# A staging buffer of two slots in place of four, with its load issued one step ahead instead of three

## The chip, the cores and the metric

One core of one Trainium2 chip runs the whole program in one launch. The metric is device time in microseconds, the median of 3 runs. One more execution was recorded by the hardware profiler; times inside the kernel are read from it.

## The reference, cut to what matters

```python
x = x + _L0_xattn_ref(ctx_512, _layernorm(x), ...)   # graph attention, 4 x 512 rows
x = x + _L0_ffn_ref(_layernorm(x), ...)              # 8 experts, each row goes to 2
x = x + _L1_xattn_ref(_layernorm(x), ctx_512, ...)
x = x + _L1_ffn_ref(_layernorm(x), L1_ffn_w_gate, L1_ffn_w_up, L1_ffn_w_down)

# _L0_ffn_ref, the stage in which the change lies (512 columns, 352 hidden):
top_w, sel = jax.lax.top_k(x_flat @ gate_w.T, 2)
top_w = jax.nn.softmax(top_w, axis=-1)
h = jax.nn.silu(einsum('nd,efd->enf', x_flat, gate_proj)) * einsum('nd,efd->enf', x_flat, up_proj)
out = einsum('end,ne->nd', einsum('enf,edf->end', h, down_proj), tw)

# _L1_ffn_ref, whose weights (512 x 2048, 512 x 2048, 2048 x 512) are prepared in that stage:
h = silu(x @ w_gate) * (x @ w_up)
h = the 2 largest of each 4 neighbours of h, by magnitude, the others 0
out = h @ w_down
```

Everything is float32. The products keep that precision by splitting each factor into a rounded part (`hi`) and a remainder (`lo`) and adding three products (`product3`, lines L78 to L80): hi x lo, lo x hi, hi x hi.

## The kernel before

The stages run one after the other: graph attention and routing, the experts (`moe`), then the second attention and the last feed-forward layer (`ffn`). The change is in `moe`.

**The expert stage.** The rows are sorted by expert into 39 tiles of 128 rows (REAL = 39). Each engine has its own written-out order, `body(g, j, i)`, for tile g = 1 to 38, of which g = 1 to 28 run as a hardware loop with four bodies a turn (j = 0 to 3), and the rest unrolled. Tile 0 is worked ahead of the loop. Semaphores join the engines:

- TensorE, body g: gate product of tile g, transposes of the hidden rows of g-1 (`turn_hidden`), up product of g, transposes of the rows of g+1 (`turn_rows`), down product of g-1. The down product waits for the `lo` part of the hidden rows (`h_lo_done`, the tile `m_hT_lo`).
- ScalarE, body g: silu of g (L1660), `hidden_hi` of g-1 (L1664), `rows_hi` of g+1 (L1668), `result` of g-1 (L1673, the copy to `m_y`), and last `chunk_hi` of g (L1699). If g is the first tile of an expert, the gate and up weights of the next expert are rounded here (L1679).
- VectorE makes the `lo` parts (L1730, L1720, L1737) and the hidden product (L1726). GpSimd gathers the rows of tile g+3, makes the `lo` part of the down weights (L1567, at the first tile of an expert) and that of the chunk (`split_chunk`, L1573).

**The chunks.** Beside the experts this stage prepares the weights of the last layer: 32 chunks (CHUNKS) of 128 x 768 float32 (384 KB), one a step in g = 1 to 32. SP loads a chunk into `pre_raw`, ScalarE rounds it into `pre[:, k, 0]` (`chunk_hi`), GpSimd writes the remainder to `pre[:, k, 1]` (`split_chunk`), and SP stores both (768 KB) to `w_scratch` in DRAM (L1536). `pre` has two slots; ScalarE waits for the store of two steps before (`pre_kept`) and for the load (`pre_ld`). `pre_raw` has four slots. Three chunks are loaded ahead of the loop, and in body g SP loads the one that is cast in step g+3.

**SP's order** in body g: wait for the result of g-1, store it (256 KB, L1528); if the table says so (MORE), reload an expert: wait for the `lo` part of the gate and up weights of the expert just rounded, four loads (352 KB each, L57), wait for that of its down weights, three loads (256 KB each, L60); then `load_chunk` (L1542); then wait for `split_chunk` of g and store the chunk. All of these go to one queue. With these inputs SP reloads inside the loop in five bodies, g = 4, 8, 18, 21 and 26, and once ahead of it.

Of the kernel before, what the change touches and what calls it, by code (L numbers as in the profile page):

```python
# [12 lines left out]
F32 = mybir.dt.float32  # L13
# [3 lines left out]
ALU = mybir.AluOpType  # L17
# [3 lines left out]
P = 128  # L21
# [1415 lines left out]
def moe(nc, outer, dram):  # L1437
# [10 lines left out]
    with ExitStack() as ctx:  # L1448
# [22 lines left out]
        y_done = sem("m_y_done")  # L1471
        stored = [sem(f"m_stored{k}") for k in range(2)]
        gu_lo, dn_lo = sem("m_gu_lo"), sem("m_dn_lo")
        pre_raw = sb("pre_raw", [P, 4, CW])
        pre = sb("pre", [P, 2, 2, CW], F32R)
        pre_ld, pre_kept = ([sem(f"m_pre_{name}{k}") for k in range(n)] for name, n in (("ld", 4), ("kept", 2)))
        pre_hi, pre_lo = sem("m_pre_hi"), sem("m_pre_lo")
        gu_hi, dn_hi, ld_gu, ld_dn = rt["gu_hi"], rt["dn_hi"], rt["ld_gu"], rt["ld_dn"]

# [34 lines left out]
        with nc.Block() as block:  # L1514
            @block.sync
            def _(sp):
                def reload(e1):

                    sp.wait_ge(gu_lo, e1 + 1)
                    load_expert(sp, rt, dram, e1 + 1, down=False)  # L1520
                    sp.wait_ge(dn_lo, e1 + 1)
                    load_expert(sp, rt, dram, e1 + 1, gate_up=False)

                def body(g, j, i):
                    k = j % 2
                    sp.wait_ge(y_done, g + 2)
                    at = slice((g - 1) * P, g * P) if isinstance(g, int) else bass.ds((g - 1) * P, P)
                    sp.dma_start(rt["y_dram"][at, :], y[:, k, :]).then_inc(stored[k], 16)  # L1528
                    entry = table(sp, g)
                    with sp.If((entry & MORE) != 0):  # L1530
                        reload((entry & (NEXT - 1)).with_bounds(min_val=1, max_val=E - 2))
                    if not isinstance(g, int) or g + 2 < CHUNKS:
                        load_chunk(g, j, i)
                    if not isinstance(g, int) or g <= CHUNKS:
                        sp.wait_ge(pre_lo, g + 1)
                        sp.dma_start(chunk_pair(outer["w_store"], i, j), pre[:, k, :, :].bitcast(F32)  # L1536
                                     ).then_inc(pre_kept[k], 16)

                def load_chunk(g, j, i):
                    c = (j + 3) % 4  # L1540
                    sp.wait_ge(pre_lo, g)
                    sp.dma_start(pre_raw[:, c, :], chunk(dram["ffn"], i + (j + 3) // 4, c)).then_inc(pre_ld[c], 16)  # L1542

                sp.wait_ge(gu_lo, 1)
                load_expert(sp, rt, dram, 1, down=False)
                sp.wait_ge(dn_lo, 1)
                load_expert(sp, rt, dram, 1, gate_up=False)

                sp.dma_start(kd["wk_raw"][:, :], dram["wkT"]).then_inc(kd["loaded"], 16)
                sp.dma_start(kd["bk"][:, :], dram["bk"]).then_inc(kd["loaded"], 16)  # L1550
                sp.dma_start(kd["c_raw"][:, :], dram["ctxT"]).then_inc(kd["loaded"], 16)
                for k in range(2):
                    sp.sem_inc(stored[k], 16)
                    sp.sem_inc(pre_kept[k], 16)
                for c in range(3):
                    sp.dma_start(pre_raw[:, c, :], chunk(dram["ffn"], 0, c)).then_inc(pre_ld[c], 16)
                reload(1)
                pipeline(sp, body)
                sp.wait_ge(y_done, REAL + 2)
                sp.dma_start(rt["y_dram"][(REAL - 1) * P:REAL * P, :], y[:, 0, :]).then_inc(stored[0], 16)  # L1560

            @block.gpsimd
            def _(pool):
                def split_down(e1, at):

                    pool.wait_ge(dn_hi, e1 + 1)
                    pool.tensor_tensor(rt["dn_w_lo"][:, at], rt["raw_dn"], rt["dn_w_hi"][:, at].bitcast(F32),  # L1567
                                       ALU.subtract).then_inc(dn_lo, 1)

                def split_chunk(g, j):  # L1570
                    k = j % 2
                    pool.wait_ge(pre_hi, g)
                    pool.tensor_tensor(pre[:, k, 1, :], pre_raw[:, j, :], pre[:, k, 0, :].bitcast(F32), ALU.subtract  # L1573
                                       ).then_inc(pre_lo, 1)

                def body(g, j, i):
                    if not isinstance(g, int) or g + 3 < REAL:
                        pool.wait_ge(x_turned, g)
                        gather_rows(pool, rt, ident, g + 3, j % 4, got[j % 4], rt["index_ready"])
                    entry = table(pool, g)  # L1580
                    with pool.If((entry & NEXT) != 0):
                        split_down(number(entry), other(entry))
                    if not isinstance(g, int) or g <= CHUNKS:
                        split_chunk(g, j)

                for g in range(1, 4):
                    gather_rows(pool, rt, ident, g, g, got[g], rt["index_ready"])
                split_down(1, slice(1, 2))
                pool.sem_inc(pre_lo, 1)
                pipeline(pool, body)  # L1590
                for k in range(2):
                    pool.wait_ge(pre_kept[k], 16 * (1 + CHUNKS // 2))
                for k in range(2):
                    pool.wait_ge(stored[k], 16 * (1 + (REAL + 1 - k) // 2))
# [61 lines left out]
            @block.scalar  # L1656
            def _(act):
                def act_silu(g, k):
                    act.wait_ge(gate_done, g + 1)
                    act.activation(sg[:, k, :], GATE[k], ACT.Silu).then_inc(silu, 1)  # L1660

                def hidden_hi(g, k):
                    act.wait_ge(h_turned, g + 1)
                    act.copy(hT_hi[:, k, :, :], HB.rearrange("p (r n) -> p r n", r=RE)).then_inc(h_hi_done, 1)  # L1664

                def rows_hi(g, k):
                    act.wait_ge(x_turned, g + 1)
                    act.copy(xT_hi[:, k, :, :], XB.rearrange("p (d n) -> p d n", d=DC)).then_inc(x_hi_done, 1)  # L1668

                def result(g, k, stores):  # L1670
                    act.wait_ge(down_done, g + 1)
                    act.wait_ge(stored[k], 16 * stores)
                    act.copy(y[:, k, :], ACC[k]).then_inc(y_done, 1)  # L1673

                def split(e1, at, ds):

                    act.wait_ge(ld_gu, 16 * DC * e1 + 16 * DC)
                    for d in ds:
                        act.copy(rt["gu_w_hi"][:, at, d], rt["raw_gu"][:, d].unsqueeze(1)).then_inc(gu_hi, 1)  # L1679

                def body(g, j, i):
                    k = (j + 1) % 2
                    entry = table(act, g)
                    act_silu(g, k)
                    hidden_hi(g - 1, 1 - k)
                    with act.If((entry & NEXT) != 0):
                        split(number(entry), other(entry), (0, 1))
                    if not is_last(g):
                        rows_hi(g + 1, 1 - k)
                    with act.If((entry & NEXT) != 0):  # L1690
                        split(number(entry), other(entry), (2, 3))
                    result(g - 1, 1 - k, 2 * i + j // 2 + 1)
                    if not isinstance(g, int) or g <= CHUNKS:
                        chunk_hi(j, i)

                def chunk_hi(j, i):
                    act.wait_ge(pre_ld[j], 16 * i + 16)
                    act.wait_ge(pre_kept[j % 2], 32 * i + 16 * (j // 2) + 16)
                    act.copy(pre[:, j % 2, 0, :], pre_raw[:, j, :]).then_inc(pre_hi, 1)  # L1699

                act.sem_inc(y_done, 2)
                split(0, slice(0, 1), range(DC))
                rows_hi(0, 0)
                act.wait_ge(ld_dn, 16 * RE)
                act.copy(rt["dn_w_hi"][:, 0], rt["raw_dn"]).then_inc(dn_hi, 1)
                act_silu(0, 0)
                rows_hi(1, 1)
                split(1, slice(1, 2), range(DC))
                pipeline(act, body)
                hidden_hi(REAL - 1, 0)  # L1710
                act.wait_ge(kd["loaded"], 48)
                for name in ("wk", "c"):
                    act.copy(kd[name + "_hi"][:, :], kd[name + "_raw"][:, :]).then_inc(kd["hi"], 1)
                result(REAL - 1, 0, (REAL - 1) // 2 + 1)
# [1010 lines left out]
```

## Time and profile before

| what | value |
|---|---|
| median of 3 runs | 1070.16 us (1069.68 to 1071.17) |
| the profiled execution | 1071.17 us, span 1069.4 us |
| TensorE busy | 960.0 us of the span |
| VectorE, ScalarE, GpSimd busy | 644.5, 390.0, 319.7 us |
| mean granted TensorE clock | 0.944 |
| DMA | 192.33 MB, mean 180 GB/s |
| SP's queue (q1) | 86.88 MB in 35936 packets |

The span runs from the first to the last instruction; the execution's time also holds what lies around it. Busy times of the engines overlap. The granted clock is a share of TensorE's full speed, 2.4 GHz; 0.50 is 1.2 GHz. The kernel's names carry a prefix in the profile (`m_` for the expert stage), and GB/s counts each byte moved once.

### The profile page before, as it was taken

How to read it: one execution, taken by the hardware profiler on the slowest of the kernel's cores; microseconds unless marked ns; L12 is line 12 of the kernel's file. 1: busy time of each engine (PE TensorE's matmuls, PEld its weight loads, DVE VectorE, ACT ScalarE, POOL GpSimd, SP SyncE). 2: the span in 40 equal slices, each digit the busy share in tenths (PEclk: the TensorE clock that was granted, in tenths of full speed). 3: DMA queues.
4: the chain of work that ended last, by engine and by line, in shares of the span. 5: the costliest groups of instructions: out<-in, count | busy, mean ns of one | idle time of the engine just before them, and what ended most of it. 6: DMA issues, size and time to landing. Idle time of an engine off the chain costs nothing.

```text
span 1069.4 us, 15581 instructions
## 1 busy us (share of the span) xinstructions
PE 960.0 (90%) x4627; PEld 801.7 (75%) x4628; DVE 644.5 (60%) x1439; ACT 390.0 (36%) x682; POOL 319.7 (30%) x399
## 2 busy tenths in 40 slices
PE   4996639999998999654999999999999999999997
PEld 3883328888887899443878888888888888888885
DVE  7996743432342522387487785886868857665446
ACT  4876234453443542232233242332422424221221
POOL 0456024554455650224132121231221311101120
PEclk8998859999999999865999999999999999999999
DMA  8268129887789863245437426355262752545651
GB/s 334 68 146 226 40 93 340 308 308 263 248 290 319 293 229 90 90 157 158 158 119 242 150 79 197 138 183 185 85 197 95 248 169 79 158 149 161 203 152 45
DMA packets 72788, 192.33 MB, mean 180 GB/s; under 512 B 8144, under 2 KB 8272, under 8 KB 71568
## 3 DMA queue, kind: packets, MB, share of 16 engines
q0 software_dynamic: 36784, 104.62, 32.1%
q1 hardware_dynamic: 35936, 86.88, 23.0%
q8 instruction: 33, 0.54, 0.2%
q14 instruction: 35, 0.29, 0.1%
HBM read 143.49 MB, written 47.98 MB: 179 GB/s over the span
## 4 chain that ended last, share of the span: by engine, by line
PE 50%; DVE 5%; ACT 1%; DMA 1%; issue 1%; POOL 0%; DVEq 0%; POOLq 0%
PE ps L78 16%; PE ps L80 16%; PE ps L79 16%; PE ps L1863 1%; DVE raw L2542 1%; DMA moe_rows<-y_scratch,slot 1%; DVE f_hid L2558 1%; DVE f_stats L2218 0%; PE ps L2092 0%; DVE f_x_lo L2232 0%; DVE x L2577 0%; DVE x L2260 0%; DVE x L2208 0%; DVE kv_c_lo L2570 0%; ACT f_x_hi L2158 0%
## 5 line engine op out<-in xcount | busy, mean ns | idle before, releaser
L78 PE MATMUL ps<-f_x_lo,f_w 128*128 128x512 f32 (+1 forms) x520 | 204.4, 393 | 4.7 <-DVE f_x_lo L2232 2.8
L79 PE MATMUL ps<-f_x_hi,f_w 128*128 128x512 f32 (+1 forms) x520 | 203.3, 391 | 0.0
L80 PE MATMUL ps<-f_x_hi,f_w 128*128 128x512 f32 (+1 forms) x520 | 203.3, 391 | 0.0
L1428 ACT ACTIVATE moe_rows<-ps 128x512 f32<-128x512 f32 x64 | 38.1, 596 | 227.6 <-PE ps L80 227.6
L1434 DVE TENSOR_TENSOR f_hid<-moe_rows,ps 128x512 f32<-128x512 f32 x64 | 43.9, 685 | 125.9 <-PE ps L80 118.3
L78 PE MATMUL ps<-gu_w_lo,m_xT_hi 128*128 (+1 forms) x312 | 107.1, 343 | 13.5 <-issue 8.7
L78 PEld LDWEIGHTS ps<-f_x_lo,f_w 128*128 128x128 f32 x520 | 99.1, 191 | 26.4 <-DVE f_x_lo L2232 4.3
L79 PEld LDWEIGHTS ps<-f_x_hi,f_w 128*128 128x128 f32 x520 | 99.1, 191 | 20.0
L80 PEld LDWEIGHTS ps<-f_x_hi,f_w 128*128 128x128 f32 x520 | 99.0, 190 | 20.1
L78 PE MATMUL ps<-f_w,kv_c_hi 128*128 128x512 f32 x256 | 102.7, 401 | 2.3 <-DVE x L2577 2.3
L1730 DVE TENSOR_TENSOR m_hT_lo<-ps,m_hT_hi 128x384 fp32r<-128x384 f32 x39 | 21.7, 557 | 134.1 <-ACT m_hT_hi L1664 134.1
L79 PE MATMUL ps<-gu_w_hi,m_xT_lo 128*128 (+1 forms) x312 | 102.3, 328 | 0.0
L80 PE MATMUL ps<-gu_w_hi,m_xT_hi 128*128 (+1 forms) x312 | 102.2, 328 | 0.0
L79 PE MATMUL ps<-f_w,kv_c_lo 128*128 128x512 f32 x256 | 101.8, 398 | 0.0
L80 PE MATMUL ps<-f_w,kv_c_hi 128*128 128x512 f32 x256 | 101.5, 397 | 0.0
L1573 POOL TENSOR_TENSOR m_pre<-m_pre_raw,m_pre 128x768 fp32r<-128x768 f32 x32 | 59.0, 1843 | 67.4 <-ACT m_pre L1699 67.2
L1391 POOL DMA_DIRECT2D f_w<-w_scratch x52 | 37.0, 715 | 131.1 <-PE ps L80 130.2
L78 PEld LDWEIGHTS ps<-gu_w_lo,m_xT_hi 128*128 128x128 f32 x312 | 60.0, 192 | 21.4 <-issue 15.6
L1382 POOL DMA_DIRECT2D f_w<-w_scratch x52 | 38.0, 731 | 121.1 <-PE ps L80 115.4
L2577 DVE TENSOR_TENSOR x<-ps,x 128x512 f32<-128x512 f32 x64 | 42.9, 686 | 41.8 <-PE ps L80 41.8
L2542 DVE TENSOR_TENSOR raw<-kv_c_raw 128x768 bf16<-128x768 f32 (+2 forms) x96 | 60.4, 684 | 2.1 <-ACT kv_c_raw L2468 2.1
L79 PEld LDWEIGHTS ps<-gu_w_hi,m_xT_lo 128*128 128x128 f32 x312 | 60.3, 193 | 0.2
(340 smaller groups left out, 1924.6 us busy)
## 6 DMA issues: line engine op xcount, KB each, us to landing
f_w<-w_scratch POOLq DMA_DIRECT2D x52, 1024.0 KB, 5.7
f_w<-w_scratch POOLq DMA_DIRECT2D x52, 512.0 KB, 5.5
w_scratch<-m_pre SPq DMA_DIRECT2D x32, 768.0 KB
m_pre_raw<-in_ffn SPq DMA_DIRECT2D x32, 384.0 KB
raw<-in_moe_gu SPq DMA_DIRECT2D x32, 352.0 KB
y_scratch<-m_y SPq DMA_DIRECT2D x39, 256.0 KB
raw<-in_moe_dn SPq DMA_DIRECT2D x24, 256.0 KB
x<-in_x SPq DMA_DIRECT2D x4, 1024.0 KB, 12.2
```

The costliest lines, as they stand in the source:

```text
L78: eng.matmul(out, lhs_hi, rhs_lo, start=start, stop=False)
L79: eng.matmul(out, lhs_lo, rhs_hi, start=False, stop=False)
L80: return eng.matmul(out, lhs_hi, rhs_hi, start=False, stop=stop)
L1382: pool.dma_start(self.w[r][:, :, 0:2, :], self.store[RQ * QUARTER[s] + r, :, :, 0:2, :]).then_inc(self.got_gu[r], 16)
L1391: pool.dma_start(self.w[r][:, :, k, :], self.store[RQ * QUARTER[s] + r, :, :, 2, :]).then_inc(got[r], 16)
L1428: act.activation(sg[:, k % 2, :], self.gate_bank(n, r), ACT.Silu).then_inc(self.silu, 1)
L1434: dve.tensor_tensor(out, sg[:, k % 2, :], self.up_bank(n, r), ALU.mult).then_inc(self.hid_made, 1)
L1573: pool.tensor_tensor(pre[:, k, 1, :], pre_raw[:, j, :], pre[:, k, 0, :].bitcast(F32), ALU.subtract).then_inc(pre_lo, 1)
L1730: dve.tensor_tensor(hT_lo[:, k, :, :], HB.rearrange("p (r n) -> p r n", r=RE), hT_hi[:, k, :, :].bitcast(F32), ALU.subtract).then_inc(h_lo ...
L1863: ins = pe.transpose(self.AT[i][:, P * d:P * d + P], self.normed(k, i)[:, P * d:P * d + P], self.ident[:, :])
L2542: ins = dve.tensor_tensor(beats[:, at:at + w, :], mag[:, i, :].unsqueeze(1).broadcast_to([P, w, HN]), mag[:, j0:j1, :], ALU.is_ge)
L2577: dve.tensor_tensor(X[:, t, :], u.acc(n, i), X[:, t, :], ALU.add).then_inc(u.acc_free, 1)
```

## The change

`pre_raw` gets two slots, with two load semaphores. One chunk is loaded ahead of the loop instead of three. In body g SP loads the chunk that is cast in step g+1 (before: g+3), at the same place of its order, for g below 32. The slot of a chunk is now its step's parity, as for `pre`, so the cast and the split take one index k, and the cast waits for 16 x (2i + j // 2 + 1) on both semaphores. Loads, casts, splits, stores and their bytes stay as many as they were.

```diff
-        pre_raw = sb("pre_raw", [P, 4, CW])
+        pre_raw = sb("pre_raw", [P, 2, CW])
         pre = sb("pre", [P, 2, 2, CW], F32R)
-        pre_ld, pre_kept = ([sem(f"m_pre_{name}{k}") for k in range(n)] for name, n in (("ld", 4), ("kept", 2)))
+        pre_ld, pre_kept = ([sem(f"m_pre_{name}{k}") for k in range(2)] for name in ("ld", "kept"))
...
-                    if not isinstance(g, int) or g + 2 < CHUNKS:
+                    if not isinstance(g, int) or g < CHUNKS:
                         load_chunk(g, j, i)
...
                 def load_chunk(g, j, i):
-                    c = (j + 3) % 4
+                    c = (j + 1) % 2
                     sp.wait_ge(pre_lo, g)
-                    sp.dma_start(pre_raw[:, c, :], chunk(dram["ffn"], i + (j + 3) // 4, c)).then_inc(pre_ld[c], 16)
+                    sp.dma_start(pre_raw[:, c, :], chunk(dram["ffn"], i + (j + 1) // 4, (j + 1) % 4)
+                                 ).then_inc(pre_ld[c], 16)
...
-                for c in range(3):
-                    sp.dma_start(pre_raw[:, c, :], chunk(dram["ffn"], 0, c)).then_inc(pre_ld[c], 16)
+                sp.dma_start(pre_raw[:, 0, :], chunk(dram["ffn"], 0, 0)).then_inc(pre_ld[0], 16)
                 reload(1)
...
-                def split_chunk(g, j):
-                    k = j % 2
+                def split_chunk(g, k):
                     pool.wait_ge(pre_hi, g)
-                    pool.tensor_tensor(pre[:, k, 1, :], pre_raw[:, j, :], pre[:, k, 0, :].bitcast(F32), ALU.subtract
+                    pool.tensor_tensor(pre[:, k, 1, :], pre_raw[:, k, :], pre[:, k, 0, :].bitcast(F32), ALU.subtract
                                        ).then_inc(pre_lo, 1)
...
-                        chunk_hi(j, i)
-
-                def chunk_hi(j, i):
-                    act.wait_ge(pre_ld[j], 16 * i + 16)
-                    act.wait_ge(pre_kept[j % 2], 32 * i + 16 * (j // 2) + 16)
-                    act.copy(pre[:, j % 2, 0, :], pre_raw[:, j, :]).then_inc(pre_hi, 1)
+                        chunk_hi(j % 2, 2 * i + j // 2 + 1)
+
+                def chunk_hi(k, loads):
+                    act.wait_ge(pre_ld[k], 16 * loads)
+                    act.wait_ge(pre_kept[k], 16 * loads)
+                    act.copy(pre[:, k, 0, :], pre_raw[:, k, :]).then_inc(pre_hi, 1)
```

## Rows read from the trace of the kernel before

**Rows 1.** The page, busy times of the whole span.
```profile
PE 960.0 (90%) x4627; PEld 801.7 (75%) x4628; DVE 644.5 (60%) x1439; ACT 390.0 (36%) x682; POOL 319.7 (30%) x399
```

**Rows 2.** Busy time by stretch: stretch, length, engines' busy us (instructions), granted clock, DMA share, GB/s.
```profile
160.00:440.00 280.00, 265.30 (x1544) 242.69 (x1543) 97.22 (x153) 122.41 (x216) 129.89 (x144) 0.99 0.75 259
267.25:269.25 2.00, 2.00 (x15) 1.94 (x14) 1.03 (x2) 0.11 (x1) 1.76 (x4) 1.00 0.67 200
307.50:308.00 0.50, 0.44 (x2) 0.45 (x3) 0.00 (x0) 0.00 (x0) 0.00 (x0) 0.61 1.14 401
311.00:311.50 0.50, 0.50 (x6) 0.47 (x5) 0.00 (x0) 0.16 (x1) 0.50 (x1) 0.98 1.02 412
444.00:445.00 1.00, 0.00 (x0) 0.00 (x0) 0.00 (x0) 0.00 (x0) 0.00 (x0) 0.57 0.00 0
```

**Rows 3.** Waits from 160 to 430 us: us in total, times, longest.
```profile
ACT m_pre L1699 <- DMA w_scratch<-m_pre: 12.7, 5, 3.1
PE ps L78 <- issue: 9.0, 9, 2.0
```

**Rows 4.** Timeline of SP and ScalarE, a regular step: start, us, instruction.
```profile
266.78 0.34 SPq L1542 DMA_DIRECT2D m_pre_raw<-in_ffn  x1
...
271.75 0.84 ACT L1699 CAST m_pre<-m_pre_raw 128x768 fp32r<-128x768 f32 x1
...
277.88 0.58 ACT L1673 COPY m_y<-ps 128x512 f32<-128x512 f32 x1 [1.50 <-PE ps L80]
```

**Rows 5.** Timeline of SP: the first reload, and the chunk loads of all five.
```profile
194.21 1.91 SPq L57 DMA_DIRECT2D raw<-in_moe_gu  x4
...
200.41 0.33 SPq L1542 DMA_DIRECT2D m_pre_raw<-in_ffn  x1
...
229.57 0.33 SPq L1542 DMA_DIRECT2D m_pre_raw<-in_ffn  x1
...
301.24 0.33 SPq L1542 DMA_DIRECT2D m_pre_raw<-in_ffn  x1
...
324.93 0.33 SPq L1542 DMA_DIRECT2D m_pre_raw<-in_ffn  x1
...
362.20 0.33 SPq L1542 DMA_DIRECT2D m_pre_raw<-in_ffn  x1
```

**Rows 6.** Timeline of ScalarE: casts a step after each reload; two that waited.
```profile
200.49 0.84 ACT L1699 CAST m_pre<-m_pre_raw 128x768 fp32r<-128x768 f32 x1
...
208.94 0.84 ACT L1699 CAST m_pre<-m_pre_raw 128x768 fp32r<-128x768 f32 x1 [1.69 <-DMA w_scratch<-m_pre]
...
214.18 0.59 ACT L1673 COPY m_y<-ps 128x512 f32<-128x512 f32 x1 [2.34 <-PE ps L80]
...
228.81 0.84 ACT L1699 CAST m_pre<-m_pre_raw 128x768 fp32r<-128x768 f32 x1
...
299.52 0.84 ACT L1699 CAST m_pre<-m_pre_raw 128x768 fp32r<-128x768 f32 x1
...
323.31 0.84 ACT L1699 CAST m_pre<-m_pre_raw 128x768 fp32r<-128x768 f32 x1
...
360.51 0.84 ACT L1699 CAST m_pre<-m_pre_raw 128x768 fp32r<-128x768 f32 x1
...
370.10 0.83 ACT L1699 CAST m_pre<-m_pre_raw 128x768 fp32r<-128x768 f32 x1 [2.88 <-DMA w_scratch<-m_pre]
```

**Rows 7.** DMA packets between 194.25 and 205.5 us.
```profile
DMA packets 1290, 3.04 MB, mean 271 GB/s; under 512 B 127, under 2 KB 127, under 8 KB 1290
```

**Rows 8.** Timeline of TensorE: gate product to next transposes, regular and after a gap.
```profile
184.72 0.33 PE L78 MATMUL ps<-gu_w_lo,m_xT_hi 128*128 x1
...
186.66 0.27 PE L1614 MATMUL ps<-ident,m_hid 128*128 128x128 f32 x1
...
307.56 0.64 PE L78 MATMUL ps<-gu_w_lo,m_xT_hi 128*128 x1 [1.98 <-issue]
...
311.14 0.27 PE L1614 MATMUL ps<-ident,m_hid 128*128 128x128 f32 x1
```

More of the change, by code:

```diff
@@ L1583, in body @@
                     if not isinstance(g, int) or g <= CHUNKS:
-                        split_chunk(g, j)
+                        split_chunk(g, j % 2)
                 for g in range(1, 4):
```

## The prediction

> **What bounds the kernel now.** I read the page's busy times first: TensorE is busy for nine tenths of the span [rows 1], so an edit to a load queue costs or gives time only where it moves TensorE. The edit lies in the expert stage, some 280 us long and 0.95 full of TensorE work (265.30 of 280.00) [rows 2], so the next view was the waits of that stage. There ScalarE waits at the conversion cast (L1699) five times, 12.7 us in all, for a store of converted weights; TensorE's own longest group is nine waits put down to "issue", 9.0 us in all and up to 2.0 each [rows 3]. No wait for a `pre_raw` load is in that list: with three chunks in flight those loads are never late. Last, the timelines of SP's queue and of ScalarE, since the question is when a load is issued and when its cast wants it.
>
> A regular step: SP issues the chunk load at 266.78, ScalarE starts the next step's cast at 271.75, and the stage's next result copy at 277.88 [rows 4]. Now the load brings a chunk that is cast three steps on; after the change, the one cast at 271.75. That is 4.97 us of room. Between 267.25 and 269.25 DMA moved 2.00 x 200 = 0.40 MB [rows 2], which is one chunk (384 KB, 0.39 MB): it lands some 2.5 us after its issue. So in a regular step the shallower buffer costs nothing; what hides it is the TensorE work of the step, with 2.4 us to spare.
>
> A step that reloads an expert is different [rows 5]. SP sends its y store, four gate/up loads (1.44 MB, from 194.21), waits for GpSimd's split of the down weights, sends three down loads (0.79 MB), and only then the chunk load, at 200.41. The cast that needs this chunk after the change now starts at 200.49 [rows 6]: the load is issued 0.08 us ahead of its use. Five steps are like this (g = 4, 8, 18, 21, 26); their loads and casts are in [rows 5, 6].
>
> **The change, part by part.**
> *Buffers and index arithmetic* (`pre_raw` 4 to 2 slots, four semaphores to two, `load_chunk`, `chunk_hi` renumbered): same number of loads, casts, splits and stores, same bytes, same wait of the load on `pre_lo`. Cost nothing.
> *Two loads fewer in the prologue*: their 0.79 MB move into later steps, where DMA has free time in regular steps. Worth nothing, because the first cast is not late for its load now either. The second cast (g = 2) follows the prologue's reload and could be late like the five below, which would be one more such term (5 to 7 us); with 0.79 MB less ahead of that reload I take it as in time.
> *The distance from load to use, three steps to one*: everything hangs on this. The load keeps its place in SP's order, behind the reload.
>
> When does the load of a reload step land? The trace shows no landing times here, so I bound it. Below: 2.5 us, the regular step. Above: the store issued right behind it ends when ScalarE's waiting cast starts: at 208.94 in the first case and 370.10 in the last [rows 6], which is 8.53 and 7.90 us after the load's issue; the store (0.79 MB) takes about 2 us of the 400 GB/s that the busiest windows show (401 and 412) [rows 2], so the load lands by 6 us. Between them: from 194.25 to 205.5 DMA moved 3.04 MB in 127 packets under 512 B among others [rows 7]. What is ahead of the load, with it, is 1.44 + 0.79 + 0.39 = 2.62 MB, so by bytes it is down by about 204.3. The small packets come 16 to a transfer as I read them (127 is about 8 x 16, and four gate/up, three down and one chunk load are eight), which says 205.5. I take 5.0 us, near the later reading.
>
> The Trainium skill ("DMA: Bandwidth & Descriptors", section "Queues, rings and completion order") has it that each DMA engine takes the descriptors of one issuing queue in ring order. It speaks against this change: a load behind seven weight loads of one queue can't overtake them, and the byte count above agrees. The other view, a load that pays only its own time, is the second rival below.
>
> Landings by 5.0 us: 205.41, 234.57, 306.24, 329.93, 367.20, against casts at 200.49, 228.81, 299.52, 323.31, 360.51. The casts are late by 4.9, 5.8, 6.7, 6.6 and 6.7 us, 30.7 together. Queued behind the waiting cast on ScalarE are the next tile's silu, the hidden-row cast `hidden_hi`, `rows_hi` and the result copy; VectorE waits for `hidden_hi` (it makes `m_hT_lo`), and TensorE's down product for that. Not all of it reaches TensorE: from cast to next result is 6.13 us in a regular step (271.75 to 277.88) and 5.24 us where the cast was late (208.94 to 214.18) [rows 4, 6], so 0.89 us is slack. **A** = 30.7 - 5 x 0.89 = 26.2 us.
>
> *What is given back.* The casts one step further now wait 12.7 us in five waits for the store [rows 3]. After the change ScalarE gets there about 5 us later, when that store has long landed. Of the 12.7 us, 5 x 0.89 never reached TensorE: **B** = at most 8.2 us. (The third, in the step after 299.52, lies beside a TensorE stall of its own, the 1.98 us below; I still take it as recovered. If not, B is nearer 5.) The next chunk's load (204.87 in the first case) is wanted after about 211 instead of 208.94 and is behind the store and the y store, so it should just fit; nothing for it.
>
> *The clock.* TensorE will stand still for each of these 4 to 6 us. After the 1.98 us gap ahead of 307.56 the granted clock went from 1.00 to 0.50 (1.2 GHz) and was back at 0.98 from 311.0 [rows 2]; the twelve matmuls of the gate product took 3.58 us (307.56 to 311.14) where they take 1.94 us (184.72 to 186.66): 1.64 us lost [rows 8]. Between 444 and 445, after some us without a matmul, the clock fell too (0.57) [rows 2]. Gaps of 4 to 6 us are longer than the one that did it, so I take all five: **C** = 5 x 1.64 = 8.2 us. Bounds: 0 (the other gaps of the stage, up to 2 us, left its mean at 0.99) and, if half speed lasts half again as long, 12.
>
> The Trainium skill ("TensorE: Matmul & The Clock Gate", section "Why this matters for your kernels") warns against letting TensorE idle between bursts of matmuls. The row at 307.5 shows such a drop in this kernel.
>
> Sum: A - B + C = 26.2 - 8.2 + 8.2 = 26.2 us. The stage's end, the barrier and the next stage shift by as much: TensorE has no free time after step 28 to take it up. The profiled execution took 1071.17 us (span 1069.4), 1.0 above the median; the difference is applied to the median: 1070.2 + 26.2, about **1096 us**.
>
> **Rivals.**
> 1. *The waits come, the clock stays up.* For it: nine "issue" waits in this stage, and its mean clock is still 0.99 [rows 2, 3]. Against: the one of 1.98 us [rows 8]. A - B = 18.0, 1088 us. In between (some of the gaps) lies 1090 to 1094.
> 2. *Loads overtake the reload*, landing 2.5 us after issue as in a regular step. Late by 2.4, 3.3, 4.2, 4.1, 4.2 = 18.2, less 4.5 of slack is 13.8; less B is 5.6, with clocks that hold: 1076 us. Against: the byte count and the store that lands 8 us after.
> 3. *Slower than forecast*: late casts also in the step after (its load does not just fit) or regular steps that follow a reload, or landings at 6 us (+5), nothing given back (+8): 1104 to 1115 us.
> 4. *Faster*: the place is the cast two steps after the reload, where the store wait goes away; its price is up to B = 8.2 us. It decides if each load lands no more than 0.89 + 8.2/5 = 2.5 us after the present cast time, i.e. within 0.8 to 2.6 us of its issue; at no wait at all, 1062 us. The regular step's 2.5 us all but excludes it.
> 5. *No change*: the loads are hidden, 1070 us. This would need them to be issued ahead of the weights, which the order of SP's queue excludes [rows 5].
>
> **How the numbers follow.** Forecast (waits and clock, 1090 to 1101) 0.56; rival 1 0.18; rival 2 0.08; rival 3 0.12; rival 4 0.02; rival 5 0.04. Range: leave out the fastest tenth and the upper half of rival 3: 1077 to 1106. What this kernel's measurement can tell from no change is about 0.2%, 2 us. Slower 0.94, within it 0.04, faster 0.02.
>
> **What would show each step.** The waits of the stage should list ScalarE's cast <- DMA `m_pre_raw`, five times, about 30 us in all, longest near 7; the list's `w_scratch` waits should be gone or nearly so. TensorE should have five waits for `m_hT_lo` of 4 to 6 us. The granted clock should fall after each. SP's time from reload to chunk load should be unchanged (194.21 to 200.41, 6.2 us), and a regular step should keep its 6.13 us from cast to result. Wrong would make me: a second wait in the step after; weight loads that let the chunk load pass; a clock that holds; or the prologue's first casts being late.

## The result: 1100.93 us, 2.9% slower

The changed kernel takes 1100.93 us (median of 4 runs, 1099.19 to 1102.49), the kernel before beside it 1069.92 (1068.43 to 1071.17): a ratio of 1.029, 95% interval 1.0269 to 1.031. Its profiled execution took 1097.86 us with a span of 1096.2, so spans differ by 26.8 us and medians by 31.0. Of the changed kernel the profiled execution is the fastest of all five, of the kernel before it is the slowest of its four (1071.17), so the traces show 4 us less of a difference than the medians. The forecast was 1096 in a range of 1077 to 1106.

The page of the changed kernel: for the same 4627 matmuls TensorE is busy 9.3 us longer than before [rows 1], in a span 26.8 us longer. So 17.5 us of what was added is standing time, and 9.3 us is matmuls that took longer.

```profile
PE 969.3 (88%) x4627; PEld 809.3 (74%) x4628; DVE 644.6 (59%) x1439; ACT 389.6 (36%) x682; POOL 319.1 (29%) x399
```

Its waits in the expert stage, from 160 to 465 us (total, times, longest):

```profile
ACT m_pre L1698 <- DMA m_pre_raw<-in_ffn: 35.0, 7, 7.3
PE ps L78 <- DVE m_hT_lo L1729: 26.2, 6, 5.6
PE ps L78 <- issue: 4.0, 5, 1.0
```

The cast's waits for the store [rows 3] are gone, and there are 35.0 us of waits for its own load. TensorE's down product waits 26.2 us for the hidden rows, in six waits.

One such wait in the timelines. SP first: the order is that of [rows 5].

```profile
194.00 1.91 SPq L57 DMA_DIRECT2D raw<-in_moe_gu  x4
198.63 1.36 SPq L60 DMA_DIRECT2D raw<-in_moe_dn  x3
200.21 0.33 SPq L1542 DMA_DIRECT2D m_pre_raw<-in_ffn  x1
200.73 0.58 SPq L1536 DMA_DIRECT2D w_scratch<-m_pre  x1
```

ScalarE, in the same step [rows 6]: ready at 199.45, it starts the cast at 205.50, and silu, `hidden_hi` and `rows_hi` stand behind it.

```profile
198.86 0.59 ACT L1672 COPY m_y<-ps 128x512 f32<-128x512 f32 x1 [1.56 <-PE ps L80]
205.50 0.83 ACT L1698 CAST m_pre<-m_pre_raw 128x768 fp32r<-128x768 f32 x1 [6.05 <-DMA m_pre_raw<-in_ffn]
206.25 0.46 ACT L1659 ACTIVATE m_sg<-ps 128x352 f32<-128x352 f32 x1
206.61 0.47 ACT L1663 CAST m_hT_hi<-ps 128x384 fp32r<-128x384 f32 x1
206.97 0.60 ACT L1667 CAST m_xT_hi<-ps 128x512 fp32r<-128x512 f32 x1
211.48 0.59 ACT L1672 COPY m_y<-ps 128x512 f32<-128x512 f32 x1 [3.91 <-PE ps L80]
```

TensorE, its first down matmul after each of the five gaps, and the sixth wait:

```profile
207.81 0.49 PE L78 MATMUL ps<-dn_w_lo,m_hT_hi 128*128 x1 [4.47 <-DVE m_hT_lo L1729]
241.56 0.49 PE L78 MATMUL ps<-dn_w_lo,m_hT_hi 128*128 x1 [4.01 <-DVE m_hT_lo L1729]
318.46 0.79 PE L78 MATMUL ps<-dn_w_lo,m_hT_hi 128*128 x1 [5.22 <-DVE m_hT_lo L1729]
347.11 0.79 PE L78 MATMUL ps<-dn_w_lo,m_hT_hi 128*128 x1 [5.49 <-DVE m_hT_lo L1729]
390.39 0.79 PE L78 MATMUL ps<-dn_w_lo,m_hT_hi 128*128 x1 [5.62 <-DVE m_hT_lo L1729]
463.88 0.49 PE L78 MATMUL ps<-dn_w_lo,m_hT_hi 128*128 x1 [1.41 <-DVE m_hT_lo L1729]
```

The five are 24.8 us together. The sixth stands at the end of the stage, and the kernel before has it too (1.41 us at 437.63).

The stretches around the first gap (columns as in [rows 2]): no matmul, then half clock with TensorE at work, then full clock.

```profile
205.00:207.50 2.50, 0.00 (x0) 0.00 (x0) 0.39 (x1) 2.00 (x4) 1.09 (x1) 1.00 1.02 408
208.50:211.00 2.50, 2.50 (x8) 1.91 (x7) 0.20 (x1) 0.00 (x0) 1.12 (x2) 0.50 0.57 224
212.00:212.50 0.50, 0.50 (x5) 0.50 (x4) 0.00 (x0) 0.50 (x2) 0.00 (x0) 1.00 0.79 238
```

In this trace the landings are recorded too. The load issued at 200.21, the one at 382.45, and one of a regular step (269.16), each from issue to landing in us (last column):

```profile
m_pre_raw<-in_ffn SPq DMA_DIRECT2D x1, 384.0 KB, 5.3
...
m_pre_raw<-in_ffn SPq DMA_DIRECT2D x1, 384.0 KB, 5.6
...
m_pre_raw<-in_ffn SPq DMA_DIRECT2D x1, 384.0 KB, 3.0
```

The five casts waited 6.05, 5.61, 6.90, 6.98 and 7.29 us, 32.8 together; two small ones (1.61 at g = 2, 0.60 at g = 30) make the 35.0. The granted clock, read in windows of half a microsecond from 165 to 440 us, fell after each of the five and nowhere else: (1 - clock) x 2 x length sums to 27.3 us at 1.2 GHz, against 3.4 us before (the one event in [rows 2]).

### The profile page after: what moved, and what is told of

It is laid out like the page before. It is cut to its first block, busy times and chain, and to the rows that moved or that the text cites. A ratio compares the mean times of both kernels' runs of the same rounds, so it can differ in the third digit from the quotient of the medians.

```text
span 1096.2 us, 15574 instructions
## 1 busy us (share of the span) xinstructions
PE 969.3 (88%) x4627; PEld 809.3 (74%) x4628; DVE 644.6 (59%) x1439; ACT 389.6 (36%) x682; POOL 319.1 (29%) x399
## 4 chain that ended last, share of the span: by engine, by line
PE 49%; DVE 5%; ACT 1%; DMA 1%; issue 0%; POOL 0%; DVEq 0%; POOLq 0%
PE ps L78 16%; PE ps L79 16%; PE ps L80 16%; PE ps L1862 1%; DVE raw L2541 1%; DMA moe_rows<-y_scratch,slot 1%; DVE f_hid L2557 1%; DVE f_stats L2217 0%; PE ps L2091 0%; DVE f_x_lo L2231 0%; DVE x L2576 0%; DVE x L2259 0%; DVE x L2207 0%; DVE kv_c_lo L2569 0%; ACT f_x_hi L2157 0%
## 5 line engine op out<-in xcount | busy, mean ns | idle before, releaser
L78 PE MATMUL ps<-dn_w_lo,m_hT_hi 128*128 x117 | 52.3, 447 | 26.3 <-DVE m_hT_lo L1729 26.2
```

The source lines that it names most:

```text
L78: eng.matmul(out, lhs_hi, rhs_lo, start=start, stop=False)
```

## The experiments

Each kernel ran on the same chip as runs of the kernel before, to which its ratio refers.

### The distance alone: four slots, one step

```diff
 # against the kernel before
-                    if not isinstance(g, int) or g + 2 < CHUNKS:
+                    if not isinstance(g, int) or g < CHUNKS:
...
-                    c = (j + 3) % 4
+                    c = (j + 1) % 4
...
-                for c in range(3):
+                for c in range(1):
```

> The kernel before with its four slots kept and only the distance cut: one chunk loaded ahead, the load of step g is cast in step g+1. If the time is lost by the late issue (my theory), this is the changed kernel again: 1098 to 1103 us, five waits of the cast for its load of 5.6 to 7.3 us. If the two slots, their addresses or semaphores matter by themselves, it is nearer 1070 and the waits are shorter.

1097.54 us (1096.99 to 1101.13), ratio 1.0268, interval 1.0246 to 1.029. Its waits:

```profile
ACT m_pre L1699 <- DMA m_pre_raw<-in_ffn: 36.6, 8, 7.1
PE ps L78 <- DVE m_hT_lo L1730: 27.5, 7, 6.0
```

The median lies just under the expected 1098 to 1103. With all four slots in place the loss is the same, within the intervals. What costs is the distance from issue to use, not the buffer.

### Two steps

```diff
 # against the kernel before
+                    if not isinstance(g, int) or g + 1 < CHUNKS:
...
+                    c = (j + 2) % 4
...
+                for c in range(2):
```

> Four slots, load two steps ahead of the cast. A load of a reload step then has 6.7 us more; it lands 5.3 to 5.7 us after its issue, so theory: no wait for a load, and the five store waits are back: 1068 to 1072 us. Rival (each step of distance hides a part of a general DMA shortage): between, 1075 to 1090 us.

1070.24 us (1069.22 to 1072.85), ratio 1.0008, interval 0.9999 to 1.0017. One more step of distance brings everything back, the old store waits too:

```profile
ACT m_pre L1699 <- DMA w_scratch<-m_pre: 12.5, 5, 3.2
```

So the third step of distance in the kernel before buys nothing, and the second is worth all.

### Two slots, the load ahead of the reload

```diff
 # against the changed kernel, SP's body
+                    if not isinstance(g, int) or g < CHUNKS:
+                        load_chunk(g, j, i)
                     entry = table(sp, g)
                     with sp.If((entry & MORE) != 0):
                         reload(...)
-                    if not isinstance(g, int) or g < CHUNKS:
-                        load_chunk(g, j, i)
```

> The changed kernel with the chunk load put ahead of the reload in SP's order. Theory (the load is late because it stands behind the reload): it is issued some 7 us earlier, lands 3 us after its issue, none of the five waits is left; the store waits return in part: 1064 to 1072 us. Rival (the bytes in the reload steps are what is too much, whatever their order): the waits move to the weights or the store and the time stays over 1080 us.

1070.94 us (1068.95 to 1073.32), ratio 1.0013, interval 1.0001 to 1.0024. Moving two lines recovers 30 us with the same two slots, the same distance and the same bytes. The rival of too many bytes is out as the cause of the loss. But the store waits did not come back: other waits for the load stand where they were, a step after the reload, since the next load now is behind the down loads and the store.

```profile
ACT m_pre L1698 <- DMA m_pre_raw<-in_ffn: 17.5, 7, 3.6
```

The same kernel a second time, on another occasion:

> The run with the load first once more, on the same chip as the one above, to set two slots beside four slots: 1069 to 1073 us, within 0.3 percent of the kernel before.

1071.76 us, ratio 1.0016, interval 1.0005 to 1.0027.

### The load between the gate/up loads and the down loads

```diff
 # against the changed kernel, SP's body
                     with sp.If((entry & MORE) != 0):
-                        reload(...)
+                        sp.wait_ge(gu_lo, e1 + 1)
+                        load_expert(sp, rt, dram, e1 + 1, down=False)
                     if not isinstance(g, int) or g < CHUNKS:
                         load_chunk(g, j, i)
+                    with sp.If((entry & MORE) != 0):
+                        sp.wait_ge(dn_lo, e1 + 1)
+                        load_expert(sp, rt, dram, e1 + 1, gate_up=False)
```

> The changed kernel with the chunk load between the four gate/up loads and the wait for the down weights. It is issued some 2.7 us after the change of the step and 4 us earlier than in the changed kernel, but still behind 1.44 MB of its queue, which is down 5.7 us after its first issue. Theory (ring order and bytes): it lands about 1 us after the gate/up loads, late by 0.5 to 2 us: 1070 to 1080 us. Rival (only SP's blocked wait counts, not the bytes ahead): it lands 2.5 to 3 us after its issue, in time: no wait and the time of the run with the load first.

1077.05 us (1075.04 to 1080.88), ratio 1.0077, interval 1.0053 to 1.0101. SP issues the load at 196.19, four microseconds earlier than in the changed kernel, and the cast that waits for it starts at 202.01:

```profile
196.19 0.33 SPq L1548 DMA_DIRECT2D m_pre_raw<-in_ffn  x1
```
```profile
202.01 0.84 ACT L1704 CAST m_pre<-m_pre_raw 128x768 fp32r<-128x768 f32 x1 [1.79 <-DMA m_pre_raw<-in_ffn]
```

That is 5.8 us after the issue; in the other four steps it is 6.2, 5.9, 5.5 and 6.1. The casts waited 1.8 to 3.4 us for it, where 0.5 to 2 was expected. A load with no blocked wait ahead of it, but with 1.44 MB of its queue just issued, takes as long as one behind all seven. The rival, that only SP's blocked wait counts, expected 2.5 to 3 us and fell. Whether the bytes would hold up a load on another queue as well was not tried.

### Two of the five places mended

```diff
 # against the changed kernel: ahead of the reload in every fourth step only
+                    if some and j == 3:
+                        load_chunk(g, j, i)
                     entry = table(sp, g)
...
+                    if some and j != 3:
+                        load_chunk(g, j, i)
```

> The changed kernel with the load put ahead of the reload only in every fourth step (j = 3), which holds two of the five reloads (g = 4 and 8). Theory: each late load costs its share, so two fifths of the 30 us between 1070.9 and 1100 go away: 1087 to 1091 us. Rival (one or two of the places, near a loop's turn, carry most of it): nearer 1100 or nearer 1075.

1088.98 us (1086.97 to 1096.06), ratio 1.0191, interval 1.0159 to 1.0224. Three of its four runs lie between 1086.97 and 1089.75 and one at 1096.06, and why that one is longer is not known. Two fifths of the way, as expected: the places add up, at 6 us each between medians (5 us between the spans, 1096.2 and 1086.5). The casts of these two places had waited 6.05 and 5.61 us. Less the slack of 0.89 us, and less the waits of 2.76 and 3.12 us that came back a step later (with the same slack), that leaves about 3 us each; the next pair shows what is added.

### The clock: work for TensorE in the gap

```diff
 # against the changed kernel, TensorE; fill is the table's entry of two steps before,
 # given for j = 1, 2, 3 inside the loop; 1 in one run, 20 in the other
                 def down(g, k, entry, fill=None):
                     w = bass.ds((entry + 1) & 1, 1)
-                    pe.wait_ge(h_lo_done, g + 1)
                     pe.wait_ge(y_done, g + 1)
                     pe.wait_ge(dn_lo, number(entry))
+                    if fill is not None:
+                        with pe.If((fill & MORE) != 0):
+                            for _ in range(20):
+                                pe.matmul(ACC[k], xT_hi[:, 1 - k, 0, :], rt["dn_w_hi"][:, w, 1, :],
+                                          start=True, stop=True)
+                    pe.wait_ge(h_lo_done, g + 1)
```

> The changed kernel with a branch on TensorE in 21 loop steps that in the five steps with the long wait runs one extra matmul (its result is overwritten). The control for the next run: the changed kernel's 1098 to 1101 us plus what the branches cost, 0 to 15 us.

> The same with 20 extra matmuls of 512 columns (some 4.7 us at full clock) in each of the five waits, so TensorE works through most of the wait. Theory (part of the loss is the half clock after the wait): no fall of the clock in those steps, and 6 to 9 us less than with one extra matmul. Rival (the clock costs nothing, the waits are everything): the same time as with one, or longer by what 20 matmuls stick out over the wait.

With 1 matmul: 1100.11 us (1098.68 to 1102.51), ratio 1.0285, interval 1.0264 to 1.0305; the branches cost nothing that shows. With 20: 1094.3 us (1093.8 to 1098.35), ratio 1.0233, interval 1.0209 to 1.0257. With 20 useless matmuls in a wait in place of one the kernel is 5.8 us faster, a little less than the 6 to 9 expected. The cast's waits are about as long in both, and TensorE's clock is not the same. First with 1 matmul:

```profile
ACT m_pre L1705 <- DMA m_pre_raw<-in_ffn: 35.0, 7, 7.1
PE ps L78 <- DVE m_hT_lo L1736: 25.9, 7, 5.8
```
```profile
209.00:214.00 5.00, 3.94 (x12) 3.23 (x13) 1.58 (x3) 1.04 (x3) 2.76 (x4) 0.66 0.76 291
```

then with 20:

```profile
ACT m_pre L1705 <- DMA m_pre_raw<-in_ffn: 33.8, 6, 7.5
PE ps L78 <- DVE m_hT_lo L1736: 6.5, 5, 1.5
```
```profile
209.00:214.00 5.00, 5.00 (x23) 4.14 (x23) 1.58 (x3) 1.89 (x4) 3.16 (x4) 1.00 0.84 328
```

Summed over the stage as above, the time at half clock is 27.3 us with 1 and 0.0 with 20. From the late cast to the next result the five steps take 6.05, 6.40, 7.01, 6.61 and 7.09 us with 1 and 5.96, 5.11, 5.52, 4.92 and 4.69 with 20: 33.2 against 26.2. From result to result they take 67.9 against 60.5.

The run gains less than these 7.4 us. One reason is that the filler also ran in a sixth place, which the expectation does not count. The entry of tile 0 has MORE set, for the reload ahead of the loop, so the branch is taken in TensorE's body g = 2, where there is no long wait to fill. Its first run in the timeline, and all of the filler's matmuls (count, shortest, median and longest ns, first and last start):

```profile
175.38 4.83 PE L1623 MATMUL ps<-dn_w_hi,m_xT_hi 128*128 x20
L1623 PE MATMUL ps<-dn_w_hi,m_xT_hi x120: 387/389/481, 175.4 to 387.2; 128*128 x120
```

The two steps there take 17.86 us from result to result, and 14.34 with 1 matmul: 3.5 us lost to the filler itself. Two more steps (g = 20 and 30) are 3.4 us longer together, which was not looked into. So the 5.8 us between medians are what the whole edit was worth; the clock in the five waits was worth more.

### The same rule for the store: two tries with a changed GpSimd order

The store waits of the kernel before [rows 3] should have the same cause: the store stands behind the down loads. In the two runs that follow GpSimd splits the chunk ahead of the down weights, and SP issues gate/up loads, store, down loads; with four slots the chunk load stays between the gate/up loads and the store.

```diff
 # SP's body, kernel before (four slots)
                     with sp.If((entry & MORE) != 0):
-                        reload(...)
+                        sp.wait_ge(gu_lo, e1 + 1)
+                        load_expert(sp, rt, dram, e1 + 1, down=False)
                     load_chunk(g, j, i)
                     sp.wait_ge(pre_lo, g + 1)
                     sp.dma_start(chunk_pair(outer["w_store"], i, j), pre[:, k, :, :] ...)
+                    with sp.If((entry & MORE) != 0):
+                        sp.wait_ge(dn_lo, e1 + 1)
+                        load_expert(sp, rt, dram, e1 + 1, gate_up=False)
 # GpSimd's body
+                        split_chunk(g, j)
                     with pool.If((entry & NEXT) != 0):
                         split_down(number(entry), other(entry))
-                        split_chunk(g, j)
```

> The kernel before, with GpSimd's split of the chunk put ahead of its split of the down weights and SP's store of the chunk ahead of the three down loads. The store then has 0.79 MB less ahead of it. Theory (ring order, as for the load): the five store waits of 12.5 us go, and with them what of them reaches TensorE, 3 to 8 us: 1062 to 1067 us. Rival (the waits lie beside other stalls): 1068 to 1070 us.

1066.41 us (1064.63 to 1068.0), ratio 0.9964, interval 0.995 to 0.9978: 0.4% faster than before. With two slots (the same, and the load ahead of the whole reload):

> The changed kernel (two slots) with both orders mended: the chunk load ahead of the whole reload, the chunk's split and store ahead of the three down loads. Theory: no large wait of the cast for the five loads, and of the step after only part of the 2.4 to 3.6 us that the run with the load first had, since the store no longer stands between the down loads and the next load: 1065 to 1070 us, as good as or better than the kernel before with half the slots. Rival (the load of the step after is late because of the 0.79 MB of down loads, whatever the store does): 1069 to 1072 us, as with the load first.

1073.81 us (1070.55 to 1075.91), ratio 1.0028, interval 1.0016 to 1.004. My theory (1065 to 1070) missed here; the rival (1069 to 1072) was nearer, and the time lies above that too. The waits of the step after stayed,

```profile
ACT m_pre L1703 <- DMA m_pre_raw<-in_ffn: 16.5, 6, 4.1
```

and three reload steps, g = 18, 21 and 26, took 8.01, 7.52 and 8.04 us from result to result where they took 6.84, 6.67 and 6.83 before. In the four-slot run they took 8.03, 7.83 and 7.99. The cause shows on VectorE. Its split of the gate and up weights in the kernel before, and then in the four-slot run with GpSimd's order changed (count | busy us, mean ns):

```profile
L1737 DVE TENSOR_TENSOR gu_w_lo<-raw,gu_w_hi 128x704 f32 (+1 forms) x28 | 23.0, 884 | 0.0
```
```profile
L1742 DVE TENSOR_TENSOR gu_w_lo<-raw,gu_w_hi 128x704 f32 (+1 forms) x28 | 32.9, 1236 | 0.0
```

It runs at the same time as GpSimd's chunk split now:

```profile
189.38 4.93 DVE L1742 TENSOR_TENSOR gu_w_lo<-raw,gu_w_hi 128x704 f32 x4
191.65 1.92 POOL L1578 TENSOR_TENSOR m_pre<-m_pre_raw,m_pre 128x768 fp32r<-128x768 f32 x1 [3.32 <-ACT m_pre L1704]
```

Six of its seven groups of four take 4.93 us or more in place of 3.29. The Trainium skill ("SBUF — State Buffer", section "Who interferes with whom") says that a VectorE instruction with two SBUF inputs contends with a GpSimd instruction that reads SBUF; these rows agree, with 884 ns grown to 1236 on average. With two slots four of the seven groups were so long; ahead of the long step g = 21 it was another instruction, VectorE's cast of the down weights, that took 2.59 us instead of 0.95 beside GpSimd's chunk split.

### Only SP's order

```diff
 # against the four-slot run above: GpSimd's body as in the kernel before
-                        split_chunk(g, j)
                     with pool.If((entry & NEXT) != 0):
                         split_down(number(entry), other(entry))
+                        split_chunk(g, j)
```

> The run with the early store, but GpSimd's order as in the kernel before (down weights, then chunk); only SP's store stands ahead of the down loads. In the two runs with GpSimd's order changed VectorE's split of the gate and up weights ran beside GpSimd's split and took longer (4.93 us for four where it was 3.29), and the reload steps g = 18, 21 and 26 were about 1.1 us longer. Theory: without that overlap VectorE is back at 3.29 us and the store still lands in time behind 1.44 MB instead of 2.23 MB: 1060 to 1065 us. Rival (the overlap costs nothing, and the earlier split was what made the store early): store waits of 1 to 2 us return, 1066 to 1069 us.

1063.14 us (1061.82 to 1064.91), ratio 0.9938, interval 0.9922 to 0.9955: the fastest of all, 0.6% under the kernel before. VectorE's split is back to its length, the steps g = 18, 21 and 26 take 6.85, 6.81 and 6.84 us, and 2.9 us are left of the store waits:

```profile
L1742 DVE TENSOR_TENSOR gu_w_lo<-raw,gu_w_hi 128x704 f32 (+1 forms) x28 | 23.0, 885 | 0.0
```
```profile
ACT m_pre L1704 <- DMA w_scratch<-m_pre: 2.9, 4, 1.5
```

With two slots this order was not run, so there the overlap is the likely cause of the miss and not a shown one.

## Why the prediction was right, and where its sizes were off

**Direction and mechanism** held: five casts late by their loads, one per reload of the loop, and no other large wait. The load first in the queue removes the loss, distance alone brings it. The other ways in which it could have gone are settled: the load does not overtake the weights (rival 2; 5.3 to 5.6 us behind seven loads, 5.5 to 6.2 behind four), the clock does not stay up (rival 1; it fell five times of five), and rivals 3, 4 and 5 have no trace.

**The sum, term by term.** Between the two traces TensorE is busy 9.3 us more and stands 17.5 us more. It stood 24.8 us in the five waits, so elsewhere it stood 7.3 us less: 24.8 + 9.3 - 7.3 = 26.8, where the prediction had A + C - B = 26.2 + 8.2 - 8.2 = 26.2. The steps from result to result say the same: the five with a late cast took 34.1 us longer than before, the five after them 7.2 us less. The terms were off by 1.4, 1.1 and 0.9 us, and the misses partly cancel; that the sum is within 1 us is in part luck.

**A, the waits**: 26.2 us forecast, 24.8 measured, by two steps that were each wrong and cancel. The landing, taken as 5.0 us, was 5.3 to 5.6 (and the lower bound of 2.5 us, from bytes moved in a regular step, was 3.0 to landing), so the lateness came to 32.8 us where the sum had 30.7. The slack, taken as 0.89 us from one late cast, was 1.5 to 1.7 us in each of the five: the casts waited 6.05, 5.61, 6.90, 6.98 and 7.29 us, TensorE 4.47, 4.01, 5.22, 5.49 and 5.62. Two readings on the way to 5.0 us are off as well: the bytes of [rows 7] give 203.9 and not 204.3, and a store that ends 8.53 us after the load's issue and takes 2 us leaves 6.5 us and not 6 as the upper bound. The 5.0 us does not rest on either.

**C, the clock**: 8.2 us forecast, 9.3 measured as longer busy time, net of the one fall that the kernel before had and this one has not. The clock fell in each gap, as taken. Its time at half was 3.4 us in two cases and 6.8 in three, longer than the one event that the price came from, but part of the longer ones lay in the gap, where nothing ran. The pair of runs with filler shows that it is the clock and not only the wait: 7.4 us over the five steps.

**B, given back**: 8.2 us forecast, 7.3 measured. The third store wait, of which the prediction was not sure, was recovered with the stall of TensorE beside it: its step took 10.55 us from result to result before and 7.67 in the changed kernel. Why that stall went too was not tried.

**The prologue**: the cast at g = 2, taken as in time, was late by 1.61 us; its step took 7.09 us from result to result where it took 6.76 before, so 0.3 us.

**The step after the reload**: that "its load should just fit" held in the changed kernel (no wait there), because its cast, held up too, came 5 to 8 us later behind its load than before. With the load first, the cast of that step is as early as before, and it waited 2.4 to 3.6 us.

**Traces and medians**: 26.8 us between spans, 31.0 between medians, where 26.2 was forecast. The medians of the four-slot twin and of the control with one matmul lie 28.0 and 29.3 above theirs. So the forecast was 0.6 to 5 us short; of the 4 us between the two traces and the medians no trace shows where they lie, and that stays open.

## What to carry to other kernels

Before a buffer is made shallower, look at the worst step and not at the median one: what counted here is how many bytes of the same queue were issued between the free slot and the use, and five steps of 32 decided everything. If the distance must be short, move the urgent transfer ahead of the bulk in the issuing order; here that was worth as much as the slots, and the same look at the order of stores gave a faster kernel than both. Each of the five waits of TensorE cost more than its length, since the clock fell with it.

## What the runs showed that I had not expected

A transfer issued right behind 1.44 MB of its own queue lands as late after its issue (5.5 to 6.2 us) as one issued 4 us later behind 2.23 MB (5.3 to 5.6): the rest had drained while SP waited. In the changed kernel's first reload the last gate/up load, issued at about 195.6, landed 4.8 us later, just as the chunk load was issued at 200.21. Twenty matmuls that nobody needs, run in each of five waits of TensorE and once where there was none, made the kernel 5.8 us faster than with one. And the best place for GpSimd's split by the queue's order was a bad one by VectorE's: an overlap of two splits lengthened VectorE's from 884 to 1236 ns, which only a look at an engine that the edit did not touch could show.
